# Style stage of a transformer kernel: order of the transfers, and the place of the reciprocal's steps

### What does this kernel compute?

```python
q = jnp.einsum('oc,bct->bot', Wq, x) + bq[None, :, None]
k = jnp.einsum('oc,bct->bot', Wk, kv) + bk[None, :, None]
v = jnp.einsum('oc,bct->bot', Wv, kv) + bv[None, :, None]
# 16 heads of 16 channels
attn = jnp.einsum('bhqd,bhdk->bhqk', q * scale, k)
attn = jnp.where(kv_mask[:, :, None, :], attn, -jnp.inf)
attn = jax.nn.softmax(attn, axis=-1)
mean = jnp.einsum('bhqk,bhkd->bhqd', attn, v)
ex2 = jnp.einsum('bhqk,bhkd->bhqd', attn, v * v)
std = jnp.sqrt(jax.nn.relu(ex2 - mean * mean))
xn = _masked_instance_norm(x, mask)
out = (xn * std + mean) * mask.astype(x.dtype)
```

### What does the change do?

On SyncE the loads of the inputs two batches ahead (load_xc, load_keep) move from the head of a batch's transfers to behind place_recips, just ahead of place_max(b, par, 1), and place_mask moves behind place_rows of t = 0. On ScalarE rough_recip (the exponential) runs at s = 2, right behind the logarithm. On VectorE newton_in, newton_out, keep_recips and recip_count each come one step s earlier.

```diff
                     late = not (pre or first)
-                    if tail < 1:
-                        load_xc(b + 2, 0)
                     if late:
                         move_moments(b - 1, 2)
-                    if tail < 1:
-                        load_xc(b + 2, 1)
                     if tail < 2:
                         write_rows(b, 0, 0)
                     if late:
                         move_moments(b - 1, 3)
                     if tail < 2:
-                        place_mask(b, par)
-                        if tail < 1:
-                            load_keep(b + 2)
                         write_rows(b, 0, 1)
                         for kind in range(2):
                             place_rows(b, par, 0, kind)
+                        place_mask(b, par)
                     if late:
                         place_recips(b - 1)
+                    if tail < 1:
+                        load_xc(b + 2, 0)
+                        load_xc(b + 2, 1)
+                        load_keep(b + 2)
                     if not pre:
                         place_max(b, par, 1)
+                    if not pre:
                         move_moments(b, 0)
...
                             if s == 2:
                                 take_log(b - 1, second)
-                            if s == 3:
                                 rough_recip(b - 1)
...
+                        if s == 3 and late:
+                            newton_in(b - 1)
                         if s == 4 and late:
-                            newton_in(b - 1)
-                        if s == 5 and late:
                             keep_recips(b - 1)
...
+                        if s == 2 and late:
+                            recip_count(b - 1, second)
                         if s == 3 and late:
-                            recip_count(b - 1, second)
-                        if s == 4 and late:
                             newton_out(b - 1)
```

### What does the profiler show before the change?

How to read it: one execution, slowest core, us unless ns; L and a number is a source line. 1 busy time by engine, 2 the same in 40 slices (tenths; PEclk the granted TensorE clock), 3 DMA queues, 4 the chain that set the end, 5 groups by cost and what they waited for, 6 DMA issues and landing times. The chain is left out here.

```text
span 1944.7 us, 32752 instructions
## 1 busy us (share of the span) xinstructions
PE 1634.2 (84%) x11072; PEld 1120.5 (58%) x11072; DVE 1158.8 (60%) x2295; ACT 970.3 (50%) x2059; POOL 328.3 (17%) x338
## 2 busy tenths in 40 slices
PE   5888899889888888589999999179898888889872
PEld 4777777767777777478888889133232232323310
DVE  5777777778777777632222221177677766777631
ACT  3666666656666666631111111015566555566563
POOL 3011111111111112122222221000130220311211
PEclk9999999999999999789999999669999988999986
DMA  6334444544444444420000000545455635655401
GB/s 200 70 99 102 100 98 109 160 116 126 116 116 116 116 115 117 162 82 33 33 33 32 33 22 22 155 104 125 119 135 141 149 91 135 158 124 129 107 35 61
DMA packets 140668, 199.13 MB, mean 102 GB/s; under 512 B 20508, under 2 KB 72356, under 8 KB 140548
## 3 DMA queue, kind: packets, MB, share of 16 engines
q1 hardware_dynamic: 137444, 187.08, 37.4%
q0 software_dynamic: 3104, 10.49, 1.8%
HBM read 93.75 MB, written 44.56 MB: 71 GB/s over the span
## 5 line engine op out<-in xcount | busy, mean ns | idle before, releaser
L1896 DVE TENSOR_REDUCE style_mx<-style_ps_a 128x2 f32<-128x1024 f32 x256 | 309.8, 1222 | 106.3 <-PE style_ps_a L2107 105.4
L1759 ACT ACTIVATE style_probs<-style_ps_s 128x1024 f32<-128x1024 f32 x256 | 262.0, 1023 | 171.8 <-PE style_ps_s L2131 169.4
L455 ACT ACTIVATE attn_sc<-attn_sc,attn_neg_max 128x256 f32<-128x256 f32 x512 | 254.3, 501 | 74.2 <-DVE attn_neg_max L613 72.8
L613 DVE CUSTOM_DVE_ANT_0 attn_sc<-attn_sc,attn_mask_add 128x256 f32<-128x256 f32 x512 | 207.8, 462 | 18.4 <-DVE attn_sc L602 0.2
L1166 DVE TENSOR_TENSOR mlp_g_lo<-mlp_g,mlp_g_hi 128x512 fp32r<-128x512 f32 x64 | 50.5, 789 | 277.2 <-POOL mlp_g_hi L1063 277.2
L465 ACT ACTIVATE attn_probs_t<-attn_ps_t 128x1024 f32<-128x1024 f32 x128 | 130.8, 1022 | 160.8 <-PE attn_ps_t L822 160.6
L2131 PEld LDWEIGHTS style_ps_s<-style_q_stack,style_k_stack 51*128 51x128 f32 x512 | 50.2, 192 | 269.2 <-ACT style_probs L1759 186.2
L602 DVE TENSOR_TENSOR attn_sc<-attn_ps_s,attn_mask_mul 128x1024 f32<-128x1024 f32 x128 | 155.6, 1216 | 82.6 <-PE attn_ps_s L810 60.0
L1119 ACT ACTIVATE mlp_g<-mlp_ps_h,mlp_b_col 128x256 f32<-128x256 f32 x128 | 53.8, 472 | 297.6 <-PE mlp_ps_h L1223 297.6
L2131 PE MATMUL style_ps_s<-style_q_stack,style_k_stack 51*128 51x512 f32 x512 | 135.1, 524 | 62.8 <-DMA style_q_stack<-style_max_rows 31.6
L822 PE MATMUL attn_ps_t<-attn_ident,attn_sc 128*128 128x128 f32 x1024 | 137.9, 279 | 16.9 <-ACT attn_probs_t L465 16.9
(11 more groups left out here) (175 smaller groups left out, 3481.3 us busy)
## 6 DMA issues: line engine op xcount, KB each, us to landing
attn_q_stack<-attn_qk_hi SPq DMA_DIRECT2D x256, 64.0 KB, 2.1
style_qk_rows<-style_qk_hi SPq DMA_DIRECT2D x32, 512.0 KB, 3.1
attn_k_stack<-attn_qk_hi SPq DMA_DIRECT2D x240, 64.0 KB, 2.0
style_q_stack<-style_qk_rows SPq DMA_DIRECT2D x32, 384.0 KB, 6.8
style_k_stack<-style_qk_rows SPq DMA_DIRECT2D x32, 384.0 KB, 9.4
attn_q_stack<-attn_qk_lo SPq DMA_DIRECT2D x128, 64.0 KB, 2.0
x<-attn_x_res SPq DMA_DIRECT2D x16, 512.0 KB, 3.0
style_qk_rows<-style_qk_lo SPq DMA_DIRECT2D x32, 256.0 KB, 3.7
```

The costliest lines, as they stand in the source:

```text
L455: nc.scalar.activation(sc[:, u % NS, h, t, :], sc[:, u % NS, h, t, :], ACT.Exp, bias=neg_max[:, u % NS, h, t:t + 1], scale=-1.0, accum_out ...
L613: nc.vector.tensor_tensor_reduce(out=sc[:, s, h, t, :], in0=sc[:, s, h, t, :], in1=mask_add[:, t, :], scale=-1.0, scalar=3e38, op0=ALU.add ...
L1759: nc.scalar.activation(probs[:, hg % 2, 2 * m:2 * m + 2, i, :], ps_s[:, :, :], ACT.Exp, scale=SCALE).then_inc(exped, 1)
L1896: nc.vector.tensor_reduce(mx[:, 2 * (m % 2) + i, m // 2 % 4::4], ps_a[:, half_of(b, key), :, :], axis=AX.X, op=ALU.max).then_inc(turn_read, 1)
```

### How long did it take before?

| what | before |
|---|---|
| median of 3 runs | 1953.0 us (1950.13 to 1955.53) |
| profiled execution, its own time | 1946.44 us |
| its span | 1944.7 us |
| TensorE matmuls (PE) busy | 1634.2 us, 84% |
| VectorE (DVE) busy | 1158.8 us, 60% |
| ScalarE (ACT) busy | 970.3 us, 50% |
| GpSimd (POOL) busy | 328.3 us, 17% |
| mean granted TensorE clock | 0.934 |
| DMA queue of the program's transfers (q1) | 187.08 MB, 37.4% of 16 engines |

### Faster or slower?

Run time went up by 0.99%.

The kernel became slower: 1973.58 us (median of 4 runs, 1970.64 to 1976.24) against 1954.26 us for the kernel before (4 runs, 1950.13 to 1955.73), a ratio of 1.0099 with a 95% interval of 1.0078 to 1.012, which is 19 us.

A forecast was written before the change was run, and what follows sets the result against it. TensorE, nearly gapless in the style stage, was held by late q_stack maxima and k_stack rows. Gains of 21 us for maxima and 5 us for clock, less 1 us for ScalarE, made about 25 us: likeliest 1928 us, range 1897 to 1952 us.

The forecast's parts named there:

- put back only half of the gain: Style stage queue: input loads, by then issued just ahead of the maxima, put back perhaps half of the gain.
- the maxima in place 3 us sooner per batch: Style stage, q_stack: row maxima land 3 us sooner per batch, 21 us over seven batches.
- The way to the other side: Maxima write behind 1 MB of loads: 7 to 8 us, not 4.90; 2 us lost in six batches, 1965 us; slower 0.13.
- the rows would land some 4 us sooner: Style stage, k_stack: behind the loads' old place, rows without the 1 MB ahead land some 4 us sooner.
- most of the 9.7 us of waiting for them go: TensorE's wait for the rows in k_stack, 9.7 us over eight batches, mostly goes.
- their broadcasts largely out of the queue: Reciprocals ready one of sixteen steps sooner (3 to 5 us); four broadcasts largely leave the queue before maxima are written.
- the clock kept may add 5 us: TensorE in the style stage: clock kept after a shorter stop may add 5 us of gain.
- the two ScalarE operations side by side cost 1 us: ScalarE in the style stage: the pair of operations side by side may cost 1 us.

### Why was the prediction wrong?

The forecast was 1928 us, faster by 25 us; the kernel took 1973.58 us, slower by 19 us than the 1954.26 us of before.

**The main cause is the 1 MB of input loads issued just ahead of the row maxima.** With the loads moved and nothing else changed, the kernel took 1975.03 us; with everything else changed and the loads left at the head, 1952.17 us; with the loads one place later, behind the maxima, 1952.22 us; with the loads in the changed place but cut to 32 KB each, 1956.29 us. In the profiled executions TensorE's wait for the maxima rose from 31.6 to 49.5 us. Over four batches of the loop the 32 KB of maxima were issued 5.0 us behind the first broadcast of the reciprocals in place of 2.6 us, and their write to DRAM took 8.1 us in place of 5.7 (means): together 4.8 us later per batch.

**That the loads ahead of the maxima would put back only half of the gain, and leave the maxima in place 3 us sooner per batch.** This is the step that failed most. The maxima came later: in the same four batches the change cost 4.5 us each (335.0 us against 317.0 us). The way to the other side was named in the prediction, with a chance of slower of 0.13: the loads stand whole in front of the maxima, the write takes 7 to 8 us, 2 us are lost in each of six batches, and the time is 1965 us. That is the mechanism that the runs showed, but its 2 us per batch were less than half of the cost: the write did grow by 2.4 us, and the 2.3 us by which SyncE came to it later were left out. The prediction also took 4.90 us for the write of before, which is the shortest of seven (4.9 to 7.3 us). And the maxima had no room for a delay, as TensorE already waited for them in the kernel before. The write took 7.3 to 8.7 us behind the loads and broadcasts, and 1.6 us where nothing stood ahead. That the maxima wait for the loads at all agrees with the Trainium skill's page "DMA: Bandwidth & Descriptors", section "Queues, rings and completion order": on each DMA engine the descriptors of one issuing engine's queue are consumed in order.

**That behind the loads' old place the rows would land some 4 us sooner, and most of the 9.7 us of waiting for them go.** They didn't. The placing of q_stack and k_stack took as long as before. The profile page's median times from issue to landing (KB each, us) after the change are these; before they were 6.8 and 9.4:

```profile
style_q_stack<-style_qk_rows SPq DMA_DIRECT2D x32, 384.0 KB, 6.9
style_k_stack<-style_qk_rows SPq DMA_DIRECT2D x32, 384.0 KB, 9.5
```

In six batches of the loop the k rows were read back into k_stack 3.9 to 5.6 us after their write was issued before the change (median 4.3), and 4.0 to 5.6 us after it (median 4.0): 0.2 us was gained where 4 us was forecast. With the mask row behind the rows, TensorE's wait at that place went from 9.7 to 12.2 us in total. With everything else changed, the loads behind the maxima in place of the head took only 1.6 us off this wait (10.0 to 8.4 us). The slow part, reading the rows back from DRAM into the stacks, took the same with the loads ahead of it and without them. In the batch around 1600 us of the kernel before the loads had landed at about 1616 us (1607.64 and 1609.55, plus 6.1 and 6.4 us), and the first of these reads was issued at 1619.39.

**That the reciprocals, ready one step sooner, would have their broadcasts largely out of the queue before the maxima are written.** They were ready sooner and left no sooner. Counted from the write of the k rows, their own write to DRAM was issued 3.3 us earlier in the batches of the loop (8.7 us behind it in place of 12.0). But it now stands right behind k_stack and took 6.2 us in the median where it had taken 2.5. The times from issue to landing of this write (min, median, max, 1390 to 1840 us), before and after:

```profile
DMA to landing us min/median/max: 2.0/2.5/3.3
```

```profile
DMA to landing us min/median/max: 5.9/6.2/6.8
```

So the first broadcast was issued 14.1 to 15.4 us behind the write of the k rows before, and 14.6 to 15.5 us behind it now. The early finish was spent waiting in the queue. Only in the last batch, which has no rows to place, did the broadcasts leave sooner: 4.8 us ahead of the maxima (1890.69 to 1895.48) in place of 2.4 us before (1862.51 to 1864.93), and the write of the maxima took 3.9 us (1895.48 to 1899.39) in place of 5.9 us (1864.93 to 1870.80).

**That the clock kept may add 5 us, and the two ScalarE operations side by side cost 1 us.** No clock was won: the mean granted clock was 0.930 against 0.934, and eight matmuls behind a stop still take 1.86 us where they take 0.99 us elsewhere. In the batch around 1660 us TensorE was busy 1.64 us from 1660 to 1665 us and 0.91 us from 1665 to 1670 us, and in the latter the granted clock was 0.50, which is 1.2 GHz, the lower of its two levels; the mean was 0.58 from 1670 to 1675 us and 1.00 in the 5 us behind that. The wait for ScalarE grew from 23.7 to 26.8 us, and to 26.1 us where only the loads were put back; that run took as long as the kernel before, so it isn't seen in the time.

### What carries over to other kernels?

A transfer is moved together with what then stands behind it in the queue: before large loads that nobody needs soon are moved away from one small urgent transfer, look which small urgent transfer comes next, and put the loads behind that one. A result that is ready earlier gains nothing if its transfer then joins a full queue, so read the time from issue to landing and not the time of the last instruction that made it. And a wait in the trace names the last to arrive: compare what that transfer takes in an empty queue (here 1.6 us for the maxima) with what it takes where it stands, over all batches and not in one, to see what the transfers ahead of it cost.

### What did the runs show of the hardware?

The four broadcasts of the reciprocals, 512 KB in all, keep few DMA engines busy for long. The view of the DMA queues of the changed kernel, 1653 to 1657 us, in forty slices (tenths of the 16 engines, then GB/s):

```profile
DMA  0000000000000050411222222223221212122222
GB/s 0 0 0 0 0 0 0 0 0 0 0 0 0 0 164 0 82 61 61 102 102 102 102 102 102 102 82 123 102 102 61 82 61 102 61 82 82 82 102 102
```

They move about 100 GB/s at a fifth of the engines' time, where the row writes around 1635 us in the same trace reach 377 to 410 GB/s at nine tenths. The Trainium skill's page "DMA: Bandwidth & Descriptors", section "Why a DMA increments its semaphore by 16 and not by 1", says that a transfer uses the largest number of engines up to 16 that divides the slowest dimension (of a size above 1) of both sides. The broadcast's source has 4 rows there, so by that rule 4 of 16 engines, and the share of about 0.2 agrees.

The maxima land more by the broadcasts than by their own issue. Wherever no large loads stand between, they were in DRAM 7.9 to 9.9 us after the first broadcast, in the kernel before, in the changed one, and in those with the loads elsewhere; issued 2.4 to 3.1 us after it their write took 4.9 to 7.4 us, and issued 4.8 us after it, in the last batch, 3.5 to 4.8 us. Where nothing stood ahead it took 1.6 us (half 0 of the maxima in the kernel before, 1600.67 to 1602.24). By the rule of that page of the Trainium skill the maxima, which have 16 rows, would have a part on the same four engines and wait for these. No run here changed the broadcasts, so this last step is argued and not shown.
